# Seven gather buffers instead of eight, and loads of weights that start at the issue of gathers

### What is the reference?

```python
def _moe(x, sel, W1, W2):          # T = 1250 tokens, k = 2 choices, E = 64 experts
    C = CAP_FACTOR * T * k // E
    se = sel.reshape(-1)
    ...
    buf = jnp.zeros((E, C, d), x.dtype).at[se, posc].add(xr)
    h = jax.nn.gelu(jnp.einsum('ecd,edf->ecf', buf, W1), approximate=False)
    y = jnp.einsum('ecf,efd->ecd', h, W2)
    out = y[se, posc] * keep[:, None].astype(x.dtype)
    return out.reshape(T, k, d)

x = x + _moe of _layernorm(x), averaged over the k = 2 choices
```

### Which lines change?

NB goes from 8 to 7 and LEAD from 6 to 5. The buffer given up (`KSUM`) is filled, behind the loads of experts 0 to 3, with the first 512 columns of expert 23; the later load of expert 23's first half then brings 512 columns instead of 1024. GpSimd writes a mark behind the second and the fourth gather; the load of expert 17 waits for the first mark, those of 18 and 22 for the second, where all three waited for the landing of the second gather. The gather of pair 31 moves from behind pair 23 to behind pair 24.

```diff
-NB, LEAD = 8, 6
+NB, LEAD = 7, 5
-LATE_GATHERS = {22: (29,), 23: (30, 31)}
+LATE_GATHERS = {22: (29,), 23: (30,), 24: (31,)}
+        MARK = sb("MARK", [128, 2])
-        XG = [TM2[:, 0, :], TM2[:, 1, :], TM2[:, 2, :], XG4[:, :], KSUM[:, :], RB[:, 0:512], RB[:, 512:1024], big(4608, D)]
+        XG = [TM2[:, 0, :], TM2[:, 1, :], TM2[:, 2, :], XG4[:, :], RB[:, 0:512], RB[:, 512:1024], big(4608, D)]
 ...
+            if e == NR and first < D:
+                return KSUM[:, first:first + size]
 ...
-            return 2 if e in SPLIT_W else len(PARTED) if e % NR == NR - 1 else 1
+            return 3 if e == NR else 2 if e in SPLIT_W else len(PARTED) if e % NR == NR - 1 else 1
 ...
                 gather_pair(r)
+                if r % 2 == 1:
+                    G.memset(MARK[:, r // 2:r // 2 + 1], 0.0).then_inc(s_pool, 1)
 ...
-                sp.dma_start(weights(e, 1024 * h, 1024), we_in[e][:, 1024 * h:1024 * h + 1024]).then_inc(landing, 16)
+                first = D if e == NR and h == 0 else 1024 * h
+                size = 1024 * h + 1024 - first
+                sp.dma_start(weights(e, first, size), we_in[e][:, first:first + size]).then_inc(landing, 16)
 ...
+            sp.dma_start(KSUM[:, :], we_in[NR][:, 0:D]).then_inc(sd_we[NR // 2], 16)
 ...
-            sp.wait_ge(sd_xg[1], 16)
-            for e in (17, 18, 22):
+            sp.wait_ge(s_pool, 8)
+            load_expert(17)
+            sp.wait_ge(s_pool, 9)
+            for e in (18, 22):
                 load_expert(e)
```

### What did one profiled run look like?

The page is one execution under the profiler, slowest core; times in us unless marked ns, Lnnn a source line. Parts: engine busy times, 40 slices in busy tenths (PEclk is TensorE's granted clock), DMA queues, the critical chain, the costliest instruction groups (busy, mean ns, idle before and its releaser), DMA issues.

```text
span 545.6 us, 8618 instructions
## 1 busy us (share of the span) xinstructions
PE 527.0 (97%) x2858; PEld 369.1 (68%) x2858; DVE 346.7 (64%) x985; ACT 254.9 (47%) x557; POOL 89.8 (16%) x119
## 2 busy tenths in 40 slices
PE   9899999999999999999999999997999999999896
PEld 7344544554599888899999999985555545454555
DVE  6979797889664655448886233497544444445667
ACT  4878586567455443046664211447434333434200
POOL 2304012000000000000000000004344444454200
PEclk9999999999999999999999999999999999999999
DMA  8600000000100009091008222987999999999978
GB/s 306 215 2 1 2 0 2 1 0 2 45 34 1 1 4 364 24 378 71 0 1 348 77 78 96 414 333 241 375 407 415 416 415 409 416 415 412 415 292 322
DMA packets 32426, 105.70 MB, mean 194 GB/s; under 512 B 4656, under 2 KB 10033, under 8 KB 25340
## 3 DMA queue, kind: packets, MB, share of 16 engines
q1 hardware_dynamic: 23852, 88.54, 41.9%
q0 software_dynamic: 4880, 9.78, 4.7%
q10 hardware_dynamic: 3648, 6.80, 3.4%
HBM read 93.48 MB, written 17.84 MB: 204 GB/s over the span
## 4 chain that ended last, share of the span: by engine, by line
PE 73%; DMA 14%; DVE 5%; issue 3%; SPq 2%; ACT 2%; DVEq 1%; POOL 0%; ACTq 0%; POOLq 0%
PE PS L540 8%; PE PS L539 8%; PE PS L541 8%; PE PS L628 6%; DMA BIG<-in_we 6%; PE PS L855 6%; PE PS L869 5%; PE PS L591 4%; PE PS L657 4%; PE PS L658 4%; PE PS L580 4%; DMA BIG<-xx_rows,TIDX 4%; PE PS L774 3%; PE PS L617 3%; DMA BIG<-y_rows 2%
## 5 line engine op out<-in xcount | busy, mean ns | idle before, releaser
L539 PE MATMUL PS<-ROUND 128*128 128x416 f32 (+3 forms) x232 | 83.9, 361 | 0.0
L540 PE MATMUL PS<-ROUND 128*128 128x416 f32 (+3 forms) x232 | 83.6, 360 | 0.0
L541 PE MATMUL PS<-ROUND 128*128 128x416 f32 (+3 forms) x232 | 83.4, 359 | 0.0
L869 PE MATMUL PS<-BIG 128*64 128x512 f32 x208 | 52.9, 592 | 0.2 <-DVE BIG L1295 0.2
L1109 DVE BATCH_NORM_STATS2 BST<-BIG 128x6 f32<-128x416 f32 (+1 forms) x36 | 20.7, 590 | 44.0 <-ACT BIG L1473 35.4
L539 PEld LDWEIGHTS PS<-ROUND 128*128 128x128 f32 (+1 forms) x232 | 43.5, 188 | 2.6
L541 PEld LDWEIGHTS PS<-ROUND 128*128 128x128 f32 (+1 forms) x232 | 43.5, 188 | 2.5
L540 PEld LDWEIGHTS PS<-ROUND 128*128 128x128 f32 (+1 forms) x232 | 43.5, 187 | 2.4
L657 PE MATMUL PS<-ROUND 128*128 128x416 f32 (+3 forms) x120 | 43.7, 364 | 0.0
L658 PE MATMUL PS<-ROUND 128*128 128x416 f32 (+3 forms) x120 | 42.2, 352 | 0.0
L989 DVE TENSOR_SCALAR BIG<-BIG 128x180 f16<-128x180 f16 (+20 forms) x157 | 42.2, 317 | 0.0
(11 more groups left out here) (276 smaller groups left out, 972.4 us busy)
## 6 DMA issues: line engine op xcount, KB each, us to landing
BIG<-in_we SPq DMA_DIRECT2D x46, 1024.0 KB, 20.6
BIG<-in_we SPq DMA_DIRECT2D x12, 512.0 KB, 13.7
y_rows<-KVB SPq DMA_DIRECT2D x19, 256.0 KB
BIG<-y_rows SPq DMA_DIRECT2D x9, 512.0 KB, 8.6
EXTRA<-in_we SPq DMA_DIRECT2D x4, 1024.0 KB, 19.4
XA<-in_we SPq DMA_DIRECT2D x4, 1024.0 KB, 14.8
BIG<-in_wqkvp SPq DMA_DIRECT2D x3, 1024.0 KB, 10.5
XA<-in_we SPq DMA_DIRECT2D x6, 512.0 KB, 26.3
```

Of the source, the lines that this page charges most:

```text
L539: mm(o, ah, bh, start=first, stop=False)
L540: mm(o, ah, bl, start=False, stop=False)
L541: return mm(o, al, bh, start=False, stop=last)
L869: ins = mm(PS[64 * j:64 * j + 64, b, :], HT[:, s, 128 * f2 + 64 * j:128 * f2 + 64 * j + 64], weights(2 * r + j, 1024 + 512 * f2, 512), sta ...
```

### How fast was the old version?

| | |
|---|---|
| median of 3 runs | 546.79 us (546.05 to 547.03) |
| profiled execution, its span | 547.47 us, 545.6 us |
| TensorE busy | 527.0 us (97%), 2858 matmuls |
| VectorE, ScalarE, GpSimd busy | 346.7, 254.9, 89.8 us |
| DMA | 105.70 MB, mean 194 GB/s; 407 to 416 GB/s in most slices from 395 us on |
| loads of weights, 1 MB into the ring | median 20.6 us from issue to landing |
| SyncE's wait for the second gather ahead of the loads of 17, 18 and 22 | 6.4 us |
| ScalarE idle ahead of the squares, ended by gathers | 33.7 us |

### What did the forecast say?

The prediction took the gather's cycle, 12.85 us per two pairs instead of 8.80, as the bound: 36 us lost, some 8 us given back at the end, net about 28 us slower, so 574 us, range 552 to 588.

### What happened to the run time?

Change in run time: +5.9%.

The changed kernel takes 578.36 us (576.49 to 583.15, six runs) against 547.13 us for the kernel before (546.05 to 548.77, six runs). The ratio is 1.0591, with a 95% interval of 1.0571 to 1.0612: about 31 us slower.

The account below looks back on a forecast made before the run.

Parts of the forecast that it names:

- The cycle: Expert stage: eviction, scatter, gather, squares, root, later eviction would span two pairs, taking 12.85 us against 8.80 us of work.
- the eight turns: Expert stage, turns while the weights stream: each 4.05 us longer than the work, 32 us in all.
- ten turns: Expert stage, odd pairs 9 to 27: their gathers meet the longer turn, costing 36 us in all.
- The last two turns: Expert stage, with less traffic: estimated 2 us each, as a gather on quiet queues took 3.24 us.
- The early loads and the part of expert 23: Weight loads: expert 17's starts up to 2.3 us sooner, expert 23's quarter takes out about 0.6 us; both swallowed.
- the term of the end: End of the kernel: reading the results, no longer sharing the queues with weights, may give back some 8 us.

### Why was the prediction right, and the term that missed?

The main cause is the shorter lead of the gathers. GpSimd gathers the rows of pair r + 5 behind the scatter of pair r, where it was pair r + 6, and a root that VectorE computes ahead of an eviction needs the squares of that gather. This makes a closed cycle: eviction, scatter, gather, squares, root, a later eviction. It spans two pairs of experts instead of three. The kernel before with only its lead changed from six to five took 581.43 us, against 546.83 us for the kernel before and 578.36 us for the whole change.

**The cycle.** The prediction said that this cycle would span two pairs and set the pace, with turns of 12.85 us (5.95 us beside a gather of 6.9 us) in place of 8.8 us of work. The mechanism was right. In the trace after, the eight turns for which it gave that figure took 11.53 to 14.35 us but for one of 10.18, and 13.02 us on average. Two that the chain of waits follows were 13.08 us with a gather of 7.24, and 14.39 us with one of 8.41, so the part that is not the gather was 5.84 and 5.98 us. VectorE's waits for the squares went from 10.3 to 45.3 us. Taking roots and squares one pair later in the changed kernel, which lengthens the cycle by a pair, brought the waits to 4.1 us and the time to 557.94 us. A late gather also holds TensorE by a second way, which the prediction did not name: ScalarE takes a GELU only behind the squares that wait for the gather, and TensorE waited 27.6 us for GELUs between 385 and 560 us, against 0.8 us before. The chain takes this way twice, behind the gathers issued at 489.04 and 513.24 us. How much of the loss each way would bring alone was not separated.

**The size of the loss.** The prediction put 36 us on ten turns, 32 on the eight and 2 us on each of the last two. The profiled execution lost 38.0 us up to the last scatter. It was 583.15 us long, 4.8 us above the median; a typical run, with 31.2 us lost in all and the same 2.2 us given back later, comes to an estimated 33 us. The single turns told here are those of that longest execution.

The last two turns were mis-sized. They took 14.23 and 9.83 us, 5.4 and 1.0 us beyond the 8.8 us of work. The prediction held them cheap because a gather "on quiet queues" had taken 3.24 us. But the queues were not quiet then: from 375.58 to 378.82 us the DMA engines were 0.77 busy and moved 316 GB/s. And the gather in the turn of 14.23 us, issued at 513.24, took 8.23 us while they were 0.71 busy with 227 GB/s. So less traffic did not bring a short gather, and what sets a gather's time stays open.

TensorE also met a slow clock, which was no term of the prediction's sum. Six times between 418 and 530 us the granted clock fell to 0.50 or close to it (0.53 in one 3 us window), where it was 1.00 from 400 to 520 us before. Four of these stretches lie beside the chain of waits, which goes through gathers, squares and roots there, and add nothing to it. The other two lie on it. Behind a wait of 5.18 us for the GELU, TensorE's 16 `up` matmuls (L858) took 3.61 us instead of 1.88. On the chain after:

```profile
489.04 8.07 DMA BIG<-xx_rows,TIDX
...
497.67 0.19 ACT BIG L1508
...
498.23 0.49 ACT BIG L1528
...
498.85 0.66 PE PS L864 x2
499.51 0.85 PE PS L848 x4
500.37 3.61 PE PS L858 x16
503.98 1.89 PE PS L872 x8
...
513.24 8.23 DMA BIG<-xx_rows,TIDX
```

Against the rows at the full clock (0.37, 0.44, 1.88, 1.72 us) the four matmul rows are 2.6 us more; the second such place, from 523.20 us, adds 2.4 us in the same way.

**The early loads and the part of expert 23.** The prediction said that their gain, 2.3 and 0.6 us of the DMA's stream, would vanish behind the cycle. Alone in the kernel before, the earlier start of the loads was worth 1.2 us (545.62 against 546.83 us), about half of the bound. The whole change is 3.1 us quicker than its shorter lead alone (2.6 us by the ratios to the kernel before in each comparison), so it seems that not all of the gain vanished; which of the buffer, the quarter and the loads brought it was not separated. Seven buffers also have a price where the lead stays: the changed kernel with a lead of six took 554.55 us, 7.7 us more than the kernel before; its gathers waited 28.0 us in all for scatters that had to empty their buffers.

**What missed: the term of the end.** The prediction let the reading of the results give back 8 us, as it no longer shares the queues with weights. It gave back 2.2 us: from the scatter of pair 28 to the end the span is 29.8 us before and 27.6 us after. The step was mis-sized since it looked only at the transfer that ended the chain before. First the end of the chain before, then that of the chain after:

```profile
526.64 13.57 DMA BIG<-y_rows
...
540.90 0.14 DVE BIG L1339
```

```profile
561.29 1.94 PE PS L872 x8
563.23 0.43 PE PS L894
...
576.91 0.24 PE PS L895
```

With the reading quicker (its longest transfer took 11.9 us instead of 13.57), TensorE's final products of the three late pairs end the kernel, 563.23 to 577.15 us, 13.92 us and so no shorter than the transfer was. They had been running beside it all along, from 526.55 to 541.08 us before. In the kernel with only the lead changed the end gave back 2.2 us as well (scatter of pair 28 at 515.80 and 551.42, spans 545.6 and 579.0).

So a term of the end that was 6 us too generous met a loss that in a typical run was some 3 us smaller than forecast. That 574 us stood as near to 578.36 as it did is in part luck, as the two errors offset each other. (28 us on 546.79 are 574.8 us; the forecast said 574.)

With the DMA engines fully busy (1.02, 414 GB/s) a gather took 7.71 us, and with 0.77 and 316 GB/s 3.24 us; loads of 1 MB took a median of 20.6 us when issued between 365 and 430 us of the kernel before, and of 31.1 us between 430 and 530 us. The Trainium skill, in DMA: Bandwidth & Descriptors, section SWDGE vs HWDGE vs iDMA, says that transfers described by GpSimd's software and by the hardware go to different internal queues of a DMA engine, which takes them in turn. No run here shows the taking in turn, and the 8.23 us at a share of 0.71 is a gather that the traffic alone does not explain.

### What carries over to other kernels?

A lead in a pipeline is not only a number of buffers: follow each transfer that it issues to the instruction that first waits for it, then back to what allowed the issue, and divide the length of that cycle by the pairs it spans. If the quotient is already at the pace (13.66 us for three pairs at 4.40 here), one step less of lead costs the difference in every turn. Here that was some 4 us a turn, and earlier loads, worth 1.2 us alone, could not pay for it. A buffer fewer is cheaper if the lead stays (7.7 us over the kernel before) or if the consumers move back by a pair (11.1 us), but neither of these was as quick as the kernel before.

### What was not expected of the hardware?

The granted clock fell although TensorE counted as 93% busy over the whole span. The windows of the changed kernel (busy us of five engines and their counts, granted clock, DMA share, GB/s):

```profile
490.00:496.00 6.00, 3.67 (x25) 1.64 (x24) 0.34 (x2) 0.00 (x0) 2.10 (x3) 1.00 0.96 331
496.00:500.00 4.00, 1.15 (x6) 1.14 (x6) 1.77 (x11) 1.57 (x4) 0.00 (x0) 0.67 1.01 418
500.00:504.00 4.00, 4.00 (x20) 2.19 (x20) 1.12 (x4) 1.20 (x3) 1.96 (x2) 0.50 0.90 376
504.00:508.00 4.00, 4.00 (x28) 1.89 (x27) 1.69 (x6) 1.67 (x4) 0.56 (x2) 0.97 0.49 122
```

TensorE stood still for 5.18 us up to 498.85, and from 500 to 504 us ran at 0.50, that is at 1.2 instead of 2.4 GHz, before the clock came back. Six of TensorE's nine waits for a GELU were followed by such a stretch of 0.50, so a wait that delays a pair can make the matmuls behind it slower too. Over the six executions the mean granted clock was 0.972 to 0.982; over thirteen of the kernel before it was 0.992 to 0.998. The Trainium skill, in TensorE: Matmul & The Clock Gate, section Part 1: The HAM clock gate, says that the throttled clock is the default and that activity releases it. The rows agree: it fell behind a wait and rose behind work.
